# The order of GpSimd's queue in the first attention: the mask of a diagonal tile ahead of the addition of the tile before it

## The chip, the cores and the metric

One core of one Trainium2 chip runs the whole program. The time is device microseconds (us) of one execution. The engines have the short names of the profile: PE is TensorE (matmuls), PEld its weight loads, DVE is VectorE, ACT is ScalarE, POOL is GpSimd, SP is SyncE, which issues transfers.

## The reference, cut to what matters

Eight sublayers (four attentions or mixers, each with a feed-forward part) follow each other on a residual of 2048 tokens by 128 columns. The change lies in the first, `_L0_attn_ref`: causal attention of 16 heads of 64 columns, with one oddity: scores behind the diagonal are set to 0, not to minus infinity, so that they keep a weight of exp(0 - max).

```
q = einsum('hdk,bsd->bshk', W_Q, x) + b_Q        # k, v likewise
scores = einsum('bqhk,bphk->bhqp', q, k) / sqrt(64)
scores = where(causal, scores, 0.0)
z = einsum('bhqp,bphk->bqhk', softmax(scores), v)
attn_out = einsum('bqhk,hkd->bqd', z, W_O) + b_O
```

## The kernel before, in words

`l0_attention` (line 188) works on pairs of heads, eight of them, and in each pair on four blocks b of 512 queries. A block needs the key tiles k = 0 to 4b + 3 of 128 keys each; one pair (b, k) is an item, and a pair of heads has 4 + 8 + 12 + 16 = 40 of them, in the order of `items`. That makes 320 items or steps in all, numbered n (or s) through all pairs. The last four items of a block are diagonal: only some of its queries see the keys, so that these tiles shrink to 512, 384, 256 and 128 queries for each of the two heads (`width`), 1024, 768, 512 and 256 elements per partition.

One item takes these operations, each on its engine's own queue, tied by semaphores:

- TensorE, `qk` (lines 383 to 401): scores of keys by queries, L397, and the negative maximum of each query added by a second product, L400. They go to one of three slots of a PSUM ring, `ring`, which the preparation units share.
- ScalarE, `exps` (L503): the exponentials, into one of six buffers `prob`. It waits for `pv_done` and for the addition of item n - 6.
- GpSimd, for a diagonal item, a mask (`affine_select`, L606) on the first 128 queries of both heads, in place in `prob`; it waits for `exp_done`.
- TensorE, `pv` (lines 403 to 418, products on L416): values times probabilities, one step behind the scores. It waits for the mask of a diagonal item, for the exponentials of another.
- GpSimd, `add_up` (L576, and for block 0 a copy, L572): adds the tile to the sum of the block's tiles, from which TensorE makes the denominators (`den`, L427), three steps behind the block's last item.

At the first item of a block GpSimd has nothing to add. It does `weigh` (L555, L556) there instead, two products with `e0`, the weight of a masked score, which ScalarE computes at L524; they stand for all keys behind the diagonal. DVE adds them to the block's result (L704, `add_masked`) and to the denominators (L712), divides (L714, L720), and adds the projected block to the accumulator (L678).

TensorE's queue is written out by hand. A step s is `qk(s)`, then units `between[s]`, then `pv(s - 1)`, then the denominators if one is due, then units `behind_pv[s]`. The units of pairs 1 to 7 prepare the next pair while this one runs: the products for q and k (L439), v (L444), the part behind the diagonal (L450), and a second, cheaper product of queries and keys (L461) of which DVE takes the maxima (L667, L669). ScalarE moves q and k out of PSUM (L511, L513); DVE splits them (casts on L634, differences on L636) and takes v (L652). Three steps before a pair begins, TensorE turns the maxima (unit "row", L465), ScalarE copies them (L517), and SyncE lays them out as rows with six transfers (L627). `qk` of a pair's first item waits for these with `row_moved`. While the last pair runs there is nothing left to prepare.

GpSimd's loop over the steps, lines 602 to 612, is what changes: for each step its mask, if it is diagonal, then its addition or its weighing. `add_up` waits for `exp_done` of its own item, for its own mask, and for the addition before it.

After the loop comes a layernorm of the accumulated result in a block of its own (line 757), and then the other sublayers, each behind a barrier of all engines.

Of the kernel before, what the change touches and what calls it, by code (L numbers as in the profile page):

```python
# [187 lines left out]
def l0_attention(nc, X, K, W):  # L188
# [5 lines left out]
    items = [(b, k) for b in range(NB) for k in range(TPB * (b + 1))]  # L194
    NI = len(items)
    first_of = {b: items.index((b, 0)) for b in range(NB)}
    last_of = {b: items.index((b, TPB * (b + 1) - 1)) for b in range(NB)}
    NS = PAIRS * NI
    blocks = [(p, b) for p in range(PAIRS) for b in range(NB)]

    def width(n):
        b, k = items[n % NI]
        return min(BANK, (b + 1) * BANK - k * P)

    def diagonal(n):
        b, k = items[n % NI]
        return k >= TPB * b
# [22 lines left out]
    for p in range(PAIRS):  # L230
# [5 lines left out]
        for i, u in enumerate(preparing(p) if p else []):  # L236
            if p == 1:
                s = START + i * (NI - 4 - START) // PREP
            else:
                s = (p - 1) * NI + i * (NI - 6) // PREP  # L240
            if u[0] == "row":
                s = p * NI - 3
# [20 lines left out]
    with sublayer(nc) as sp:  # L263
# [92 lines left out]
        with nc.Block() as block:  # L356
            @block.tensor
            def _(pe):
# [71 lines left out]
                def unit(u):  # L430
# [14 lines left out]
                    elif kind == "suffix":  # L445
                        if p == 0:
                            pe.wait_ge(S["xsufT_ready"], NB)
                        for i in range(2):
                            b = 2 * u[2] + i
                            last = nc.tensor.matmul(ps[:, i * BANK:(i + 1) * BANK], wv[:, pair], xsufT[:, b * BANK:(b + 1) * BANK], start=True, stop=True)  # L450
                    elif kind == "max":
                        _, _, t, j = u
                        w = min(BANK, (t + 1) * P - j * BANK)
                        if p == 0 and (t, j) in ((0, 0), (NT // 2, 0)):
                            pe.wait_ge(S["mid_ready"], 4 if t else 2)
                        if p > 0 and (t, j) == (NT - 1, 0):
                            pe.wait_ge(S["mid_ready"], 4 * (p + 1))
                        for i, (qpart, kpart) in enumerate(((qhi, khi), (qhi, kmid), (qmid, khi))):
                            for h in range(2):
                                r = slice(h * DH, (h + 1) * DH)  # L460
                                last = nc.tensor.matmul(ps[:, h * BANK:h * BANK + w], qpart[r, t * P:(t + 1) * P], kpart[r, j * BANK:j * BANK + w],  # L461
                                                        start=(i == 0), stop=(i == 2))
                    elif kind in ("row", "part"):
                        pe.wait_ge(S["row_split"], 6 * (row_number(u) + 1))
                        last = nc.tensor.transpose(ps[0:6 * NT, 0:P], nparts[:, :, :, :].rearrange("p h i t -> p (h i t)"), K.ident[:, :])  # L465
                    elif kind == "e0":
                        b = u[2]
                        last = nc.tensor.matmul(ps[:, 0:BANK], halves3[:, :], negrow[:, p % 2, b * BANK:(b + 1) * BANK], start=True, stop=True)
                    else:
                        o = blocks.index((p, u[2]))  # L470
                        pe.wait_ge(S["z_ready"], o + 1)
                        for j in range(TPB):
                            last = nc.tensor.matmul(ps[:, j * P:(j + 1) * P], zT[:, o % 2, j * P:(j + 1) * P], wo[:, p, :], start=True, stop=True)
# [71 lines left out]
            @block.gpsimd  # L545
            def _(pool):
                def weigh(o):
                    p, b = blocks[o]
                    pool.wait_ge(S["e0_ready"], o + 1)
                    if o >= 2:  # L550
                        pool.wait_ge(S["z_read"], o - 1)
                        pool.wait_ge(S["den_read"], o - 1)
                    pool.wait_ge(S["dve_used"], used_to["suffix", p, b // 2])
                    cols = slice(b * BANK, (b + 1) * BANK)
                    nc.gpsimd.tensor_tensor(sufE[:, o % 2, :], sufT[:, p % 2, cols], e0[:, :], ALU.mult).then_inc(S["weighed"], 1)  # L555
                    nc.gpsimd.tensor_tensor(cntE[:, o % 2, :], behind[:, cols], e0[:, :], ALU.mult).then_inc(S["weighed"], 1)  # L556

                def add_up(n):
                    p, (b, k) = n // NI, items[n % NI]
                    o, w = blocks.index((p, b)), width(n)  # L560
                    pool.wait_ge(S["exp_done"], n + 1)
                    if diagonal(n):
                        pool.wait_ge(S["mask_done"], masks_to[n])
                    total = psum_of[:, o % 2, :].rearrange(two, h=2)
                    before = total
                    if k == 1:
                        if o >= 2:
                            pool.wait_ge(S["den_done"], o - 1)
                        if w == BANK:
                            before = prob[:, (n - 1) % PROBS, :].rearrange(two, h=2)  # L570
                        else:
                            nc.gpsimd.tensor_copy(psum_of[:, o % 2, :], prob[:, (n - 1) % PROBS, :]).then_inc(S["copied"], 1)  # L572
                            pool.wait_ge(S["copied"], p + 1)
                    else:
                        pool.wait_ge(S["summed"], adds_to[n] - 1)
                    nc.gpsimd.tensor_tensor(total[:, :, BANK - w:BANK], before[:, :, BANK - w:BANK], prob[:, n % PROBS, :].rearrange(two, h=2)[:, :, 0:w],  # L576
                                            ALU.add).then_inc(S["summed"], 1)

                nc.gpsimd.memset(later[:, NT - 1, :], 0.0).then_inc(S["cleared"], 1)
                nc.gpsimd.memset(ones3[:, :], 0.0).then_inc(S["set_up"], 1)  # L580
                nc.gpsimd.memset(halves3[:, :], 0.0).then_inc(S["set_up"], 1)
                pool.wait_ge(S["set_up"], 2)
                for h in range(2):
                    nc.gpsimd.memset(ones3[h * DH:h * DH + 3, :], 1.0).then_inc(S["set_up"], 1)
                    nc.gpsimd.memset(halves3[h * DH:h * DH + 3, h * DH:(h + 1) * DH], 1.0).then_inc(S["set_up"], 1)
                    pool.wait_ge(S["set_up"], 4 + 2 * h)
                pool.wait_ge(S["cleared"], 1)
                for i, t in enumerate(range(NT - 2, -1, -1)):
                    pool.wait_ge(S["x_ready"], NB - (t + 1) // TPB)
                    if i >= 1:  # L590
                        pool.wait_ge(S["later_step"], i)
                    nc.gpsimd.tensor_tensor(later[:, t, :], later[:, t + 1, :], x[:, t + 1, :], ALU.add).then_inc(S["later_step"], 1)
                pool.wait_ge(S["later_step"], NT - 1)
                nc.gpsimd.memset(negrow[:, :, :], 0.0).then_inc(S["neg_cleared"], 1)
                pool.wait_ge(S["acc_begun"], 1)
                for b in range(NB):
                    pool.wait_ge(S["set_up"], 6 + 2 * b)
                    nc.gpsimd.iota(spot, pattern=[[-1, BANK]], base=T - 1 - b * BANK, channel_multiplier=0).then_inc(S["set_up"], 1)
                    pool.wait_ge(S["set_up"], 7 + 2 * b)
                    nc.gpsimd.tensor_copy(behind[:, b * BANK:(b + 1) * BANK], spot).then_inc(S["set_up"], 1)  # L600

                for s in range(NS):
                    if diagonal(s):
                        pool.wait_ge(S["exp_done"], s + 1)
                        v = prob[:, s % PROBS, :].rearrange(two, h=2)[:, :, 0:P]
                        nc.gpsimd.affine_select(out=v, in_=v, compare_op=ALU.is_ge, fill=0.0, base=0, pattern=[[0, 2], [1, P]],  # L606
                                                channel_multiplier=-1).then_inc(S["mask_done"], 1)
                    b, k = items[s % NI]
                    if k:
                        add_up(s)  # L610
                    if k == 0:
                        weigh(blocks.index((s // NI, b)))

            @block.sync
            def _(sync):
# [2787 lines left out]
```

## Time and profile before

| | us |
|---|---|
| median of 3 runs | 3739.62 |
| lowest and highest run | 3737.28, 3740.67 |
| the profiled execution | 3737.84 |
| its span, first to last instruction | 3735.5 |
| TensorE's mean granted clock | 0.935 of full |
| PE, DVE, ACT, POOL busy (share of the span) | 85%, 64%, 47%, 50% |
| first attention, with its main loop | about 63 to 1113 |

The profile describes one execution. A row of its timeline says: start in us from the span's start, duration in us, engine, line, operation, tile written <- tiles read, shapes, how many instructions are merged in it, and in brackets how long the engine was idle before it and whose work ended that idle time. "issue" is idle time that nothing shown ended.

### The profile page before, as it was taken

The numbers are of one execution on the slowest core, as the hardware profiler recorded it, in microseconds if no ns is written. First come the engines' busy times: TensorE is split into PE (matmuls) and PEld (weight loads), VectorE is DVE, ScalarE is ACT, GpSimd is POOL, SyncE is SP. The second block draws the span as 40 slices with busy tenths as digits, with TensorE's granted clock in tenths as the row PEclk, the third lists the DMA queues.
The fourth block names the chain that finished last, engine by engine and source line by source line (L and its number), as shares of the span: only waits on it lengthen the run. The fifth ranks groups of instructions, "written<-read, shape, count | busy, mean of one in ns | idle before, by whom it ended". The sixth has DMA issues, their size and how long they took to land. (4 is left out here: it accounts for less than half of the span.)

```text
span 3735.5 us, 52239 instructions
## 1 busy us (share of the span) xinstructions
PE 3164.6 (85%) x19641; PEld 1725.9 (46%) x19641; DVE 2382.3 (64%) x3808; ACT 1741.6 (47%) x2873; POOL 1884.6 (50%) x1355
## 2 busy tenths in 40 slices
PE   5999999999977798949997998677678777897998
PEld 3333333333323498922223333455447456445665
DVE  6876877777624698852114444999876676687112
ACT  2223333333335476748892223767366465233332
POOL 3567777777782587743122443555553442355000
PEclk9999999999998899979998999788799999897899
DMA  1000000000000000000001001000000100000000
GB/s 44 1 1 1 1 1 1 1 1 1 1 1 26 1 1 2 1 5 2 1 2 54 0 0 40 10 1 1 3 1 7 36 1 8 31 6 10 37 0 11
DMA packets 23511, 33.26 MB, mean 9 GB/s; under 512 B 9530, under 2 KB 19492, under 8 KB 22308
## 3 DMA queue, kind: packets, MB, share of 16 engines
q1 hardware_dynamic: 23268, 30.02, 2.5%
q8 instruction: 153, 2.51, 0.3%
q14 instruction: 90, 0.74, 0.1%
HBM read 28.24 MB, written 1.05 MB: 8 GB/s over the span
## 5 line engine op out<-in xcount | busy, mean ns | idle before, releaser
L576 POOL TENSOR_TENSOR prob_sum<-prob_sum,prob 128x1024 f32<-128x1024 f32 (+3 forms) x264 | 527.6, 1998 | 138.4 <-ACT prob L503 116.6
L503 ACT ACTIVATE prob<-ring 128x1024 f32<-128x1024 f32 (+1 forms) x320 | 287.0, 897 | 650.8 <-PE ring L400 650.8
L669 DVE TENSOR_REDUCE bank_max<-ring 128x2 f32<-128x1024 f32 (+2 forms) x320 | 334.6, 1057 | 58.4 <-PE ring L461 52.5
L416 PE MATMUL outs<-prob,v 128*64 128x512 f32 (+3 forms) x1280 | 304.7, 554 | 20.3 <-POOL prob L606 20.3
L397 PE MATMUL ring<-q,k 64*128 64x512 f32 (+3 forms) x1280 | 313.6, 567 | 7.7 <-issue 3.9
L1457 ACT ACTIVATE prob<-scores 128x1024 f32<-128x1024 f32 (+3 forms) x320 | 266.3, 894 | 42.7 <-PE scores L1397 42.5
L1024 POOL TENSOR_TENSOR all_sums<-sim_tile 128x1024 f32<-128x1024 f32 x128 | 248.0, 1968 | 60.6 <-DVE picked L1108 36.2
L1142 PE MATMUL weights<-diag_rz,picked 128*128 128x128 f32 x2048 | 243.2, 280 | 38.6 <-ACT diag_rz L1052 23.3
L1142 PEld LDWEIGHTS weights<-diag_rz,picked 128*128 128x128 f32 x2048 | 237.3, 195 | 43.4 <-ACT diag_rz L1052 23.8
L1848 POOL TENSOR_TENSOR hidden<-hidden,weight_rows 128x512 f32<-128x512 f32 x108 | 135.5, 1269 | 175.1 <-DVE hidden L1876 89.2
L1471 POOL TENSOR_TENSOR prob<-prob,causal_k 128x256 f32<-128x256 f32 x128 | 91.1, 738 | 220.2 <-ACT prob L1457 220.0
L2093 PE MATMUL y<-wo_gated,prods 128*128 128x128 f32 x512 | 108.2, 349 | 100.6 <-DVE prods L2198 100.6
L1046 ACT ACTIVATE all_exps<-all_sums,neg_best 128x512 f32<-128x512 f32 x256 | 170.5, 681 | 28.0 <-DVE picked L1108 22.6
L397 PEld LDWEIGHTS ring<-q,k 64*128 64x128 f32 x1280 | 101.7, 185 | 168.4 <-issue 114.5
L1108 DVE SCALAR_TENSOR_TENSOR picked<-all_sums,best,all_exps 128x512 f32<-128x512 f32 x256 | 176.6, 735 | 3.2 <-PE weights L1142 2.1
L1872 DVE TENSOR_TENSOR silu<-sigmoid,gate 128x512 f32<-128x512 f32 (+1 forms) x108 | 74.1, 686 | 153.5 <-ACT sigmoid L1811 153.5
L1660 DVE SCALAR_TENSOR_TENSOR X<-y,expert_weights,X 128x128 f32<-128x128 f32 x128 | 36.0, 344 | 207.6 <-PE y L1627 207.6
L1811 ACT ACTIVATE sigmoid<-gate 128x512 f32<-128x512 f32 (+1 forms) x108 | 64.3, 596 | 221.6 <-PE up L1752 221.6
L2439 POOL TENSOR_TENSOR prob<-prob,rden 128x1536 f32<-128x1536 f32 x32 | 88.1, 2752 | 155.2 <-DVE rden L2563 155.2
L1650 ACT ACTIVATE hidden<-gate,b 128x512 f32<-128x512 f32 x128 | 88.0, 687 | 151.8 <-PE gate L1617 151.6
L1413 PE MATMUL outs<-prob,v_and_ones 128*32 128x512 f32 (+3 forms) x1280 | 151.0, 544 | 1.2 <-POOL prob L1471 1.1
L2093 PEld LDWEIGHTS y<-wo_gated,prods 128*128 128x128 f32 x512 | 93.5, 257 | 125.3 <-DVE prods L2198 119.7
(509 smaller groups left out, 7446.0 us busy)
## 6 DMA issues: line engine op xcount, KB each, us to landing
rope_tables<-const_xpos SPq DMA_DIRECT2D x2, 2048.0 KB, 7.2
w_all<-in_L_ffn_W SPq DMA_DIRECT2D x2, 2048.0 KB, 11.3
taps_of_channel<-in_l_taps SPq DMA_DIRECT2D x1, 2048.0 KB, 7.5
w_all<-in_L_ffn_Wd SPq DMA_DIRECT2D x1, 1728.0 KB, 15.9
w_all<-in_L_ffn_Wg SPq DMA_DIRECT2D x1, 1584.0 KB, 6.9
w_all<-in_L_ffn_Wu SPq DMA_DIRECT2D x1, 1584.0 KB, 10.8
wqkv<-in_L_ffn_wqkv SPq DMA_DIRECT2D x2, 768.0 KB, 8.8
X<-in_L_attn_resid_pre SPq DMA_DIRECT2D x1, 1024.0 KB, 4.9
```

The lines of the kernel that those rows point to most:

```text
L397: nc.tensor.matmul(ps[:, h * BANK:h * BANK + w], k32[r, p % 2, k * P:(k + 1) * P], q32[r, p % 2, cols], start=True, stop=False)
L416: last = nc.tensor.matmul(psZ[r, BANK - w:BANK], V[:, p % 2, k, r], prob[:, n % PROBS, h * BANK:h * BANK + w], start=(k == 0), stop=(k == ...
L503: nc.scalar.activation(prob[:, n % PROBS, :].rearrange(two, h=2)[:, :, 0:w], ring(("qk", n)).rearrange(two, h=2)[:, :, 0:w], ACT.Exp).then ...
L576: nc.gpsimd.tensor_tensor(total[:, :, BANK - w:BANK], before[:, :, BANK - w:BANK], prob[:, n % PROBS, :].rearrange(two, h=2)[:, :, 0:w], A ...
L669: nc.vector.tensor_reduce(bmax[:, :, t, j], both[:, :, 0:w], axis=AX_X, op=ALU.max).then_inc(S["dve_used"], 1)
L1024: nc.gpsimd.tensor_tensor(sums[:, n % RING, :].rearrange("p (i j) -> p i j", j=NK), bcast(simt[:, u % 2, h, :].unsqueeze(2), [P, NK, NK]), ...
L1046: nc.scalar.activation(psE[:, m % RING, :], sums[:, n % RING, i * BANK:(i + 1) * BANK], ACT.Exp, bias=nmax[:, u % 2, h:h + 1]).then_inc(S[ ...
L1108: nc.vector.scalar_tensor_tensor(out=picked[:, n % RING, half], in0=sums[:, n % RING, half], scalar=best[:, u % 2, h, TOP - 1:TOP], in1=ps ...
L1142: last = nc.tensor.matmul(psW[:, u % 2, e // TPB, (e % TPB) * P:(e % TPB + 1) * P], picked[:, n % RING, e * P:(e + 1) * P], diag[:, n % RI ...
L1413: last = nc.tensor.matmul(psO[g * Q:(g + 1) * Q, BANK - w:BANK], V[:, t, g, :], prob[:, n % RING, g % 2 * BANK:g % 2 * BANK + w], start=(t ...
L1457: nc.scalar.activation(prob[:, n % RING, :].rearrange(two, j=2)[:, :, 0:w], psS[:, n % 3, :].rearrange(two, j=2)[:, :, 0:w], ACT.Exp, scal ...
L2093: last = nc.tensor.matmul(psY[:, b, j * D:(j + 1) * D], prod[:, i, t * P:(t + 1) * P], wog[i // 2][:, u, :], start=(u == 0 and j == 0 and ...
```

## The change

The loop runs one step more. At each step the mask of step s comes first, if s is diagonal, and then the addition or the weighing of step s - 1, where it was that of step s. Nothing else is touched: not the masks, not the additions, not what they wait for.

```diff
-                for s in range(NS):
-                    if diagonal(s):
+                for s in range(NS + 1):
+                    if s < NS and diagonal(s):
                         pool.wait_ge(S["exp_done"], s + 1)
                         v = prob[:, s % PROBS, :].rearrange(two, h=2)[:, :, 0:P]
                         nc.gpsimd.affine_select(out=v, in_=v, compare_op=ALU.is_ge, fill=0.0, base=0, pattern=[[0, 2], [1, P]],
                                                 channel_multiplier=-1).then_inc(S["mask_done"], 1)
-                    b, k = items[s % NI]
-                    if k:
-                        add_up(s)
-                    if k == 0:
-                        weigh(blocks.index((s // NI, b)))
+                    if s:
+                        b, k = items[(s - 1) % NI]
+                        if k:
+                            add_up(s - 1)
+                        else:
+                            weigh(blocks.index(((s - 1) // NI, b)))
```

## Rows read from the trace of the kernel before

**Rows 1.** The page: busy time of each engine over the span.

```profile
PE 3164.6 (85%) x19641; PEld 1725.9 (46%) x19641; DVE 2382.3 (64%) x3808; ACT 1741.6 (47%) x2873; POOL 1884.6 (50%) x1355
```

**Rows 2.** First attention: stretch, length, busy PE, PEld, DVE, ACT, POOL; clock, DMA.

```profile
63.00:1110.00 1047.00, 1006.12 (x5942) 379.40 (x5940) 740.62 (x850) 338.06 (x392) 744.55 (x488) 0.99 0.00 1
```

**Rows 3.** Waits in that stretch: engine and line, whom it waited for, total, times, longest.

```profile
PEld outs L416 <- POOL prob L606: 36.6, 37, 1.6
...
PE outs L416 <- POOL prob L606: 20.3, 25, 1.2
...
PE dens L427 <- POOL prob_sum L576: 0.4, 1, 0.4
```

**Rows 4.** Timeline at the end of pair 3: TensorE, then SyncE's issues.

```profile
614.83 0.31 PE L465 MATMUL ring<-ident,neg_max_parts 128*96 128x128 f32 x1
...
617.36 0.87 PE L416 MATMUL outs<-prob,v 128*64 128x384 f32 x4 [0.47 <-POOL prob L606]
...
619.67 0.65 PE L416 MATMUL outs<-prob,v 128*64 128x256 f32 x4 [0.97 <-POOL prob L606]
621.30 1.13 PE L397 MATMUL ring<-q,k 64*128 64x512 f32 x4 [0.98 <-issue]
...
615.92 4.16 SPq L627 DMA_DIRECT2D neg_max_rows<-neg_max_partsT  x6
```

**Rows 5.** Timeline of TensorE where the last pair begins.

```profile
1006.30 1.13 PE L397 MATMUL ring<-q,k 64*128 64x512 f32 x4 [0.46 <-issue]
```

**Rows 6.** Timeline of GpSimd at the end of pair 3.

```profile
611.74 2.35 POOL L576 TENSOR_TENSOR prob_sum<-prob_sum,prob 128x1024 f32<-128x1024 f32 x1 [0.76 <-ACT prob L503]
614.04 0.41 POOL L606 TENSOR_SCALAR_AFFINE_SELECT prob<-prob 128x256 f32<-128x256 f32 x1
614.59 2.35 POOL L576 TENSOR_TENSOR prob_sum<-prob_sum,prob 128x1024 f32<-128x1024 f32 x1
616.90 0.41 POOL L606 TENSOR_SCALAR_AFFINE_SELECT prob<-prob 128x256 f32<-128x256 f32 x1
617.44 1.81 POOL L576 TENSOR_TENSOR prob_sum<-prob_sum,prob 128x768 f32<-128x768 f32 x1
619.21 0.41 POOL L606 TENSOR_SCALAR_AFFINE_SELECT prob<-prob 128x256 f32<-128x256 f32 x1
```

**Rows 7.** Timeline of the last pair: GpSimd, then TensorE, then ScalarE.

```profile
1046.98 12.76 POOL L576 TENSOR_TENSOR prob_sum<-prob_sum,prob 128x1024 f32<-128x1024 f32 x5 [0.91 <-ACT prob L503]
...
1068.91 1.27 POOL L555 TENSOR_TENSOR suffix_weighed<-suffixT,exp_masked 128x512 f32<-128x512 f32 x1 [1.03 <-ACT exp_masked L524]
...
1073.88 25.10 POOL L576 TENSOR_TENSOR prob_sum<-prob_sum,prob 128x1024 f32<-128x1024 f32 x10
...
1106.39 0.72 POOL L576 TENSOR_TENSOR prob_sum<-prob_sum,prob 128x256 f32<-128x256 f32 x1
...
1099.39 1.08 PE L416 MATMUL outs<-prob,v 128*64 128x512 f32 x4 [1.06 <-POOL prob L606]
...
1107.17 1.08 PE L427 MATMUL dens<-prob_sum,ones 128*64 128x512 f32 x4 [0.42 <-POOL prob_sum L576]
...
1057.30 1.02 ACT L503 ACTIVATE prob<-ring 128x1024 f32<-128x1024 f32 x1 [1.26 <-PE ring L400]
...
1096.36 1.02 ACT L503 ACTIVATE prob<-ring 128x1024 f32<-128x1024 f32 x1 [1.26 <-PE ring L400]
```

**Rows 8.** Timeline: GpSimd at two places, then DVE and TensorE in pair 4's block 0.

```profile
580.67 1.27 POOL L556 TENSOR_TENSOR behind_weighed<-resid,exp_masked 128x512 f32<-128x512 f32 x1
...
627.53 2.24 POOL L556 TENSOR_TENSOR behind_weighed<-resid,exp_masked 128x512 f32<-128x512 f32 x1
...
626.47 2.17 DVE L636 TENSOR_TENSOR q_mid<-q,q_hi 128x1024 bf16<-128x1024 f32 x1
...
638.82 2.34 DVE L652 TENSOR_TENSOR v<-ring,bv 128x1024 f32<-128x1024 f32 x2
...
640.16 1.13 PE L397 MATMUL ring<-q,k 64*128 64x512 f32 x4
```

## The prediction, made before the changed kernel was built

> **What bounds the kernel now.** I read the page, then the stretch of the first attention, then TensorE's waits, then the order of events around the diagonal tiles. The change touches one loop of GpSimd in the first attention, which is 1047 of the 3735.5 us [rows 1, 2]. There TensorE is busy 1006.1 us, GpSimd 744.6 us: TensorE has 41 us of idle time, no more. The waits [rows 3] say what part belongs to the masks: the array stood still 20.3 us, in 25 pieces, until a mask (L606) was done. The 36.6 us under PEld are weight loads that came late, and part of them lies behind matmuls that still ran, so they are not added. 20.3 us is the prize if every one of these waits went and nothing took its place.
>
> I call a step n = 40p + i (pair p from 0, item i); items of block b end in four diagonal tiles d0 to d3 with 1024, 768, 512 and 256 elements per partition. A listing of TensorE's timeline shows where the 25 pieces lie. Fourteen are the same two, d1 and d2 of block 3, in each of pairs 0 to 6 (0.47 and 0.97 us in pair 3 [rows 4]); they make 10.0 us. The other eleven, 10.3 us, lie in the last pair.
>
> **What follows the waits in pairs 0 to 6.** After the second one, TensorE stops again: 0.98 us "issue" before the first scores of the next pair, at 621.30 [rows 4], 0.46 us at the last border, at 1006.30 [rows 5]; over the seven borders these idles are 0.62, 0.46, 0.49, 0.98, 0.47, 0.46 and 0.46 us. qk() waits there for `row_moved`, six transfers of the maxima. Their chain is the transposition at 614.83, ScalarE's copy, then six issues from 615.92, 4.16 us long, ending at 620.08; the scores start 1.2 us later, as a landing would have it. This chain begins ahead of the waits for masks 157 and 158 and holds none of them. So what the masks give back before 621.30 is lost in front of 621.30: of the 10.0 us nothing can be gained, whatever the masks do.
>
> **The change, part by part.** No instruction is added or removed: 128 masks, 288 additions, 32 pairs of weighings (L555, L556) and 8 copies remain. What moves is the order: mask n now stands ahead of addition n-1, and with it ahead of everything that needs only exp n-1. Neither SP nor any DMA queue is touched. The new wait is the point: at the first diagonal tile of a block GpSimd now stands at `exp_done` with addition n-1 ready and undone behind it. Behind that stand the next mask, the additions and, at block 0, the weighing.
>
> *Block 3, pairs 0 to 6.* Before: addition 155 ran from 611.74 while the exponential of 156 was being made, mask 156 at 614.04, addition 156 (2.35), mask 157 at 616.90, addition 157 (1.81), mask 158 at 619.21 [rows 6]. After: GpSimd idles from the end of addition 154 to 614.0, mask 156 at the same 614.04, addition 155 (also 2.35), so mask 157 again at 616.9; then addition 156 instead of 157 lies ahead of mask 158, 2.35 - 1.81 = 0.54 us more. The wait for d1 stays 0.47; that for d2 grows from 0.97 to 1.5. TensorE has 0.46 to 0.98 us of idle time behind it, so each border moves by 0.54 minus its idle time, where that is positive: 0.08 + 0.05 + 0.07 + 0.08 + 0.08, together 0.36 us; 0.28 without the last, which counts with the last pair. The masks of blocks 1 and 2 in pairs 1 to 6 end, all down the timeline, 1.3 us or more before their PV product begins, and come up to 0.54 us later by the same rule: nothing, as long as that margin stands; without it 0.54 each.
>
> *Block 0, pairs 1 to 7.* Mask n+1 now comes ahead of weighing n, and the weighing (1.27 + 1.27 undisturbed) some 3 us later. DVE adds its result only after the four PV products of the block, over 10 us later. The additions come up to one step later; the denominators' products are three steps behind, and the exponentials wait for addition n-6. Nobody in the trace waits for an addition but one denominator, 0.4 us [rows 3]. Nothing.
>
> *The last pair.* Here no preparation for a next pair lies between steps, and TensorE would make a full step in 2.28 us (an exponential of 1.02 us and 1.26 us of ScalarE's idle time before it, at 1096.36 [rows 7]) while an addition takes 25.10/10 = 2.51. GpSimd is the bound. The end shows it: the last denominator starts at 1107.17 when addition 319 ends at 1107.11, and the remaining chain of reciprocals and projection runs behind it. GpSimd's work is the same after the change, so only its idle time counts. From 1046.98, where it last waited for an exponential, to the end it is idle once, 1.03 us in front of the weighing at 1068.91. After the change it runs out of additions before d0: in block 2 at 1046.98 + 12.76 - 2.55 = 1057.2, and exp 300 ends at 1058.32, 1.1 us idle; in block 3 at 1098.94 - 2.51 = 1096.4, exp 316 ends at 1097.38, 0.9 us. The idle 1.03 at the weighing is used up by the first of these. So the end moves by 1.1 + 0.9 - 1.0 = +1.0 us, less what TensorE arrives earlier, since there masks do come earlier. Its waits for masks there are about 1 us each (1.06 at 1099.39 [rows 7]); those that go are mostly handed back when it runs up to the next mask, so I put its lead at exp 316 at 0.5, half of one. Sum for the last pair +0.5; the bounds are -1.0 (TensorE's lead 1 us larger and GpSimd's idle time unchanged from now) and +2 (GpSimd idle 1 us more in blocks 0 and 1, no lead).
>
> **Sum**: +0.3 + 0.5 = +0.8 us on the profiled execution, 3737.84 (span 3735.5 plus 2.3 around it), 3738.6. The median of the three runs stands 1.8 above it, so 3739.62 + 0.8, about 3740.4.
>
> **A rule weighed against a row.** DVE and GpSimd disturb each other in block 0: L556 takes 2.24 us at 627.53 where it takes 1.27 at 580.67, and DVE's q_mid at 626.47, which began 0.2 us after GpSimd's L555, takes 2.17 us [rows 8]. The pattern is strict alternation: each ends when the other has ended plus its own short time. So one operation set elsewhere on GpSimd's queue can cost DVE its whole length or nothing; rival 2 prices it. The Trainium skill, SBUF — State Buffer, "Who interferes with whom", says that only the port pair shared by these two is contended, and as an exclusive lock, which speaks against any reordering beside DVE's busiest stretch: by it alone the sum could take rival 2's worst case, where by my reading of the rows it takes nothing. The trace agrees with the lock in these rows.
>
> **Rivals.**
> 1. *The prize is paid in full* (faster): all 20.3 us return, 3719. Against it: the landing at the border, which no mask precedes, and GpSimd's total in the last pair. Half of it, the last pair alone, would be 10.3 us, 3729. It would need the end to hang on TensorE, but 1107.17 hangs on addition 319. Chance of either 0.04.
> 2. *Port traffic in block 0* (slower). DVE's casts and differences of q and k run from 625.74 on and end 638.8, when V's first half is read (638.82, 1.17 us of the 2.34); TensorE's scores at 640.16 need the ring slot that this frees at 640.0 [rows 8]. If the new order put one more full operation of GpSimd (a copy or addition, 1.0 to 2.35 us) in front of a DVE operation there, the scores would come later by that less 0.2, in seven pairs: 6 to 15 us, up to 3755. It decides from 0.2 us of delay on; past 0.2% from 1.3 us. Against it: addition 159 falls before the casts, and the weighing moves from q_mid's first half to k_hi, leaving q_mid at 626.47 free; by the alternation I find the chain ending 1 us earlier, which TensorE, busy then, doesn't use. Chance 0.04.
> 3. *It changes nothing in effect*: GpSimd is never late enough for the new place to matter anywhere, no wait grows either, and the time is 3739.6. For it: blocks 1 and 2. Against it: 0.54 us at d2 of block 3, which follows from two durations. It can't be told from my forecast by the time, only by the waits; chance 0.12, and 0.80 for the forecast.
>
> **How the numbers follow.** A measurement of this kernel tells about 0.2%, 7.5 us, from no change. The forecast, with its bounds -1 and +2.5, and case 3, plus the spread of the runs (3737.3 to 3740.7) and TensorE's clock, which need not fall in the same places, make 3735 to 3745; the two rivals outside it hold 0.08. Faster by over 7.5 us 0.04, slower 0.04, same 0.92.
>
> **What would show it.** Right: the PE idle before d1 of block 3 still near 0.47, before d2 near 1.5, the idle "issue" at the borders down to 0 to 0.4, and the scores of each pair's start 1.2 us behind the end of the last issue; an idle of GpSimd before the masks of d0 where now there is none; TensorE's waits for masks falling in the last pair only, and addition 319 still the releaser of the last denominator, its time within 1 us. Wrong: the first attention shorter by 5 us or more, scores at a border starting earlier relative to the transposition, or DVE's chain of casts past the scores at the third step of block 0.

## The result and the profile after

Twenty runs of each on the same chips: 3746.26 us median after (3735.93 to 3751.51), 3737.32 before (3731.78 to 3741.43). The ratio is 1.002, its 95% interval [1.0014, 1.0026], so the change costs some 7.5 us (the medians lie 8.9 us apart). The profiled execution took 3742.66 us, its span is 3740.4. The runs after lie 15.6 us apart, those before 9.7.

The waits of the stretch from 63 to 1110 us (who waited for whom, total, times, longest) first show that the order did change: GpSimd now stands still for exponentials ahead of its masks (166.9 us, 64.6 before), and TensorE's wait for masks is hardly shorter than in [rows 3], 18.6 for 20.3 us. Its wait for DVE's maxima (L461) has grown from 2.5 us to 8.6.

```profile
POOL prob L606 <- ACT prob L503: 166.9, 59, 18.7
...
PE outs L416 <- POOL prob L606: 18.6, 25, 1.5
...
PE ring L461 <- DVE bank_max L670: 8.6, 18, 0.6
...
PE dens L427 <- POOL prob_sum L576: 1.7, 1, 1.7
```

The end of pair 3, timeline of TensorE, GpSimd and SyncE, the counterpart of [rows 4] and [rows 6]:

```profile
616.50 0.87 PE L416 MATMUL outs<-prob,v 128*64 128x384 f32 x4 [0.26 <-POOL prob L606]
...
619.19 0.65 PE L416 MATMUL outs<-prob,v 128*64 128x256 f32 x4 [1.34 <-POOL prob L606]
620.48 1.13 PE L397 MATMUL ring<-q,k 64*128 64x512 f32 x4 [0.65 <-issue]
...
613.36 0.41 POOL L606 TENSOR_SCALAR_AFFINE_SELECT prob<-prob 128x256 f32<-128x256 f32 x1 [3.04 <-ACT prob L503]
613.74 2.35 POOL L576 TENSOR_TENSOR prob_sum<-prob_sum,prob 128x1024 f32<-128x1024 f32 x1
616.04 0.41 POOL L606 TENSOR_SCALAR_AFFINE_SELECT prob<-prob 128x256 f32<-128x256 f32 x1
616.42 2.35 POOL L576 TENSOR_TENSOR prob_sum<-prob_sum,prob 128x1024 f32<-128x1024 f32 x1
618.72 0.41 POOL L606 TENSOR_SCALAR_AFFINE_SELECT prob<-prob 128x256 f32<-128x256 f32 x1
...
615.27 4.00 SPq L628 DMA_DIRECT2D neg_max_rows<-neg_max_partsT  x6
```

GpSimd's new idle time, 3.04 us ahead of mask d0, is there; behind it an addition starts 0.38 us after the mask just ahead of it began, where in [rows 6] it took 0.55. The waits at d1 and d2 are 0.26 and 1.34 us, and the scores of the next pair still start 1.2 us behind the last issue (615.27 + 4.00 + 1.21). The idle time at the border adds up to 2.25 us here, 2.42 before, but more of it now lies in one piece.

Where the time went is shown by where pairs begin (first exponential of a pair, L503, from the timeline). Before: 129.41 us for pair 1, 128.35 and 128.85 for 2 and 3, 128.33 for 4 to 6. After: 129.67, 128.73, 129.06, **129.97**, 128.70, 128.71. Two things are in it. Some 0.37 us more, seen undisturbed in pairs 2, 5 and 6; in all of pairs 1 to 6 the second item of block 2 comes that much later than before. And 1.27 more in pair 4. The latter is TensorE's clock. Two stretches of 10 us around a border (from:to, length, busy PE, PEld, DVE, ACT, POOL, granted clock as a share of 2.4 GHz, DMA):

```profile
746.00:756.00 10.00, 8.50 (x32) 2.92 (x29) 1.07 (x2) 3.01 (x4) 6.65 (x7) 0.83 0.01 2
875.00:885.00 10.00, 7.95 (x38) 3.08 (x37) 1.38 (x2) 3.75 (x6) 7.62 (x9) 1.00 0.01 2
```

and TensorE's timeline in the first of them:

```profile
748.25 1.11 PE L416 MATMUL outs<-prob,v 128*64 128x256 f32 x4 [1.34 <-POOL prob L606]
749.29 2.08 PE L397 MATMUL ring<-q,k 64*128 64x512 f32 x4
```

Behind the wait of 1.34 us the same four products take 1.11 us instead of 0.65, and the next four 2.08 instead of 1.13: for a short while TensorE runs at 1.2 GHz, not 2.4. In this one execution that happened at two of the seven borders (0.83 also at 230:240); in the one before at one.

The 0.37 us: GpSimd, DVE, then TensorE at the end of block 1 of pair 3.

```profile
536.77 1.27 POOL L576 TENSOR_TENSOR prob_sum<-prob_sum,prob 128x512 f32<-128x512 f32 x1
...
537.44 1.14 DVE L721 TENSOR_TENSOR zT<-z_sum,den_sum 128x512 f32<-128x512 f32 x1
...
539.78 0.39 PE L461 MATMUL ring<-k_hi,q_hi 64*128 64x512 bf16 x2 [0.54 <-DVE bank_max L670]
```

and the same three instructions in the kernel before:

```profile
535.34 1.27 POOL L576 TENSOR_TENSOR prob_sum<-prob_sum,prob 128x512 f32<-128x512 f32 x1
...
538.47 0.77 DVE L720 TENSOR_TENSOR zT<-z_sum,den_sum 128x512 f32<-128x512 f32 x1
...
540.44 0.39 PE L461 MATMUL ring<-k_hi,q_hi 64*128 64x512 bf16 x2 [0.17 <-DVE bank_max L669]
```

L720 (now L721) reads two operands from SBUF. Before, GpSimd's addition of d2 (535.34 to 536.61) was long over when it began; now that addition runs from 536.77 to 538.04, across L721's start at 537.44. L721 takes 0.37 us longer, the maximum behind it ends that much later, and TensorE waits that much longer for the ring slot. The same row reads 1.14 or 1.15 us in each of pairs 1 to 6, and 0.77 in all six before.

The last pair, the counterpart of [rows 7]:

```profile
1058.76 0.41 POOL L606 TENSOR_SCALAR_AFFINE_SELECT prob<-prob 128x256 f32<-128x256 f32 x1 [1.15 <-ACT prob L503]
...
1096.97 0.41 POOL L606 TENSOR_SCALAR_AFFINE_SELECT prob<-prob 128x256 f32<-128x256 f32 x1 [0.65 <-ACT prob L503]
...
1106.28 0.72 POOL L576 TENSOR_TENSOR prob_sum<-prob_sum,prob 128x256 f32<-128x256 f32 x1 [0.17 <-POOL prob_sum L576]
...
1107.06 1.97 PE L427 MATMUL dens<-prob_sum,ones 128*64 128x512 f32 x4 [1.69 <-POOL prob_sum L576]
```

From its first exponential (1009.24) to the end of addition 319 (1107.00) it takes 97.76 us, 99.44 before (1007.68 to 1107.12): 1.7 us less, although GpSimd idles ahead of both masks of d0 as forecast. From its own first exponential to there, the attention of this execution is 0.9 us longer than before: 2.6 us lost in pairs 0 to 6, 1.7 won in the last. It began 1.0 us earlier, which is why it ends at the same time. The 4.9 us by which the span is longer come behind it, in layers where nothing has changed; the part behind the attention differs by up to 10 us among the profiles here (2623.7 to 2634.2), changed or not. One profile's span can't tell a cost of 7.5 us; the pairs' lengths and the medians can.

### The profile page after: what moved, and what is told of

It reads as the page before. It is cut to its first block and busy times, and to the rows that moved or that the text cites. A ratio compares the mean times of both kernels' runs of the same rounds, so it can differ in the third digit from the quotient of the medians.

```text
span 3740.4 us, 52208 instructions
## 1 busy us (share of the span) xinstructions
PE 3164.3 (85%) x19610; PEld 1730.3 (46%) x19641; DVE 2378.2 (64%) x3808; ACT 1741.5 (47%) x2873; POOL 1869.8 (50%) x1355
## 5 line engine op out<-in xcount | busy, mean ns | idle before, releaser
L503 ACT ACTIVATE prob<-ring 128x1024 f32<-128x1024 f32 (+1 forms) x320 | 287.0, 897 | 645.2 <-PE ring L400 643.2
L416 PE MATMUL outs<-prob,v 128*64 128x512 f32 (+3 forms) x1280 | 305.4, 556 | 18.6 <-POOL prob L606 18.6
```

What stands on the lines that cost most here:

```text
L416: last = nc.tensor.matmul(psZ[r, BANK - w:BANK], V[:, p % 2, k, r], prob[:, n % PROBS, h * BANK:h * BANK + w], start=(k == 0), stop=(k == ...
L503: nc.scalar.activation(prob[:, n % PROBS, :].rearrange(two, h=2)[:, :, 0:w], ring(("qk", n)).rearrange(two, h=2)[:, :, 0:w], ACT.Exp).then ...
```

## The experiments

Each was timed against the kernel before on its own chip. First the theory that falls of the clock are what costs (the clock theory), against that of a fixed cost somewhere (the plain theory).

**1. The changed kernel again**, unaltered.

> The changed kernel once more, unaltered. Two theories of the 0.2% that it is slower. Clock theory: the idle time in front of d1 and d2 of block 3 in pairs 0 to 6, now 0.26 and 1.33 us with 0.3 us more at the border, lets TensorE's granted clock fall to 1.2 GHz at some of the seven borders, more often than before, at about 1.5 us each; expected +5 to +10 us over before, with a wide spread, and a lowered clock at one or more borders of this profile, at other borders than in the first profile. Plain theory: a fixed cost somewhere; expected the same +8 us with the spread of before.

1.0012 [1.0002, 1.0021], 3742.85 us (before: 3738.06). The clock fell at three borders, the two of the first profile (ahead of pair 1, 230:240, and ahead of pair 5, 752:762, both 0.83) and one other (361:371 reads 0.66). The cost is there again. The expected size, +5 to +10, was just missed (+4.8 between the medians). The wide spread that was expected isn't there: these 11 runs lie 9.1 us apart, the 33 before 12.3.

**2. The new order in the last pair alone.**

```diff
+                for s in range(NS + 1):
+                    late = NS - NI
+                    if s < NS and diagonal(s):
+                        mask(s)
+                    if s < late:
+                        total_up(s)
+                    elif s > late:
+                        total_up(s - 1)
```

(The edit is cut to its main lines, as are those below. `mask(s)` is the mask of step s, `total_up(s)` its addition or its weighing.)

> The new order in the last pair alone, the old one in pairs 0 to 6. Clock theory: within 3 us of before, since no border has changed, and about 7 us faster than the changed kernel. Plain theory with the cost in the last pair or behind it: +5 to +10 us over before.

0.9996 [0.9987, 1.0005], 3735.89 us. The last pair is not the cost; it takes 97.71 us, 1.7 less than before, as in the changed kernel.

**3. The new order in pairs 0 to 6 alone**, the mirror of 2.

> The new order in pairs 0 to 6, the old one in the last pair. Clock theory: +5 to +10 us over before with a wide spread, as the changed kernel. Plain theory with the cost in the last pair: within 3 us of before.

1.0021 [1.0012, 1.003], 3746.66 us. All of the cost, and the last pair's gain missing (99.98 us). In its profile the clock fell at four borders, three of which read:

```profile
361.00:371.00 10.00, 7.96 (x33) 2.94 (x31) 0.00 (x0) 2.88 (x4) 7.65 (x9) 0.83 0.02 4
493.00:503.00 10.00, 8.27 (x26) 2.94 (x24) 0.06 (x1) 2.62 (x4) 5.98 (x7) 0.66 0.02 3
625.00:635.00 10.00, 7.84 (x24) 2.86 (x25) 1.21 (x2) 3.01 (x4) 5.70 (x7) 0.83 0.02 3
```

**4. The wait filled with products that are thrown away.**

```diff
+                    more = 3 if n % NI == NI - 1 and p < PAIRS - 1 else 0
+                    for again in range(more, -1, -1):
                         for h in range(2):
...
-                            nc.tensor.matmul(..., start=True, stop=False)
+                            nc.tensor.matmul(..., start=True, stop=again > 0)
```

> The changed kernel, with the first products of the last item's scores in pairs 0 to 6 made four times instead of once (the first three are overwritten): about 1 us more of matmuls, which lies in the 1.33 us for which TensorE waits there for the mask of d2. Clock theory: TensorE's clock no longer falls at the borders, the time is within 3 us of before, 5 us or more under the changed kernel. Plain theory: the same time as the changed kernel, or more by up to 7 us.

0.9996 [0.9987, 1.0005], 3737.72 us: 5.1 us under run 1 on the same chip, by adding work. Each border has sixteen products on L399 where there were four, the wait at d2 is down from 1.33 to 0.66 us, and the clock stays up at all seven borders:

```profile
615.79 1.16 PE L399 MATMUL ring<-q,k 64*128 64x128 f32 x16
...
617.67 0.65 PE L418 MATMUL outs<-prob,v 128*64 128x256 f32 x4 [0.66 <-POOL prob L608]
```

```profile
360.00:370.00 10.00, 9.29 (x34) 3.59 (x37) 4.28 (x5) 4.62 (x7) 5.87 (x8) 1.00 0.00 1
617.00:627.00 10.00, 8.53 (x33) 3.39 (x33) 3.51 (x5) 4.83 (x6) 5.51 (x9) 1.00 0.01 3
746.00:756.00 10.00, 8.88 (x35) 3.39 (x33) 3.81 (x5) 4.83 (x6) 5.88 (x9) 1.00 0.01 1
```

Nothing else has changed against run 1, so this is the run that shows that the falls of the clock cost the time, and that idle time ahead of them brings them on. It doesn't tell the longest piece from the sum of the pieces, since both became smaller. Pairs 2 to 6 take 128.69 to 129.05 us, with the 0.37.

**5. No waits for masks, one long wait at the border.** The old order, but in block 3 of pairs 0 to 6:

```diff
+                    if s < NS - NI and s % NI == NI - 4:
+                        for n in range(s, s + 4):
+                            mask(n)
```

> The old order everywhere, but in block 3 of pairs 0 to 6 all four masks stand ahead of the four additions. TensorE then has no wait for a mask there; the first scores of the next pair still wait for the transfers of the maxima, now in one piece of some 1.9 us (0.46 + 0.97 + 0.46). Theory of the landing: no pair gets shorter, 128.3 us each where the clock stays up. Clock theory: one piece of 1.9 us lowers TensorE's clock at least as often as the changed kernel's 1.33 us did, so +3 to +10 us over before. Rival (the masks' waits are what is paid): 10 us faster than before.

1.0029 [1.002, 1.0039], 3751.14 us (before: 3740.72): the slowest kernel of the study is the one whose masks are never waited for. TensorE's timeline at the border of pair 3 has all the idle time in one piece, and the landing where it was:

```profile
621.30 0.65 PE L416 MATMUL outs<-prob,v 128*64 128x256 f32 x4
624.32 2.08 PE L397 MATMUL ring<-q,k 64*128 64x512 f32 x4 [2.37 <-issue]
```

The clock fell at all seven borders, three of which read:

```profile
360.00:370.00 10.00, 7.82 (x34) 2.95 (x32) 0.00 (x0) 2.93 (x4) 7.27 (x7) 0.83 0.02 4
621.00:631.00 10.00, 7.54 (x24) 2.60 (x26) 0.00 (x0) 1.83 (x3) 7.06 (x7) 0.66 0.02 4
881.00:891.00 10.00, 7.83 (x34) 3.04 (x36) 0.00 (x0) 2.47 (x4) 7.29 (x8) 0.83 0.01 2
```

and pairs 2 to 6 take 130.04 to 130.23 us, mostly 1.9 more than the 128.33 before. The next scores start 1.2 us behind the end of the last issue (619.12 + 3.98), as before: the landing sets the border, whatever the masks do. The 128.3 us of a pair with its clock up can't be read off, as no pair kept it. The idle time at a border is 2.0 to 2.5 us in all, little more than the 1.9 to 2.4 of the kernel before, but in one piece, and the clock falls each time. The rival, 10 us faster, is out by 20.

**6. Four masks first, and the transfers of the maxima one step earlier**, with the new order in the last pair.

```diff
-                s = p * NI - 3
+                s = p * NI - 4
```

> All four masks of block 3 ahead of its additions in pairs 0 to 6, the transposition of the maxima and its six transfers one step (2.28 us) earlier, and the changed kernel's order in the last pair. Theory of the landing: both causes of idle time at the border go, 1.9 us in each of seven pairs, 13 us, and the last pair gives 1.7 more; with no idle time left the clock stays up at the borders: 13 to 18 us faster than before, 3720 to 3725. Rival (something else waits at the border, such as the exponentials' buffers or GpSimd's four late additions): under 5 us faster.

1.0003 [0.9994, 1.0012], 3741.22 us: a miss. The border gained what was forecast, 1.8 us, but in most pairs by the fourth step of the next pair it was gone: the four additions after the masks ran into DVE's casts, masks 200 and 201 came late, and TensorE waited for both. GpSimd, then TensorE:

```profile
752.35 1.50 POOL L576 TENSOR_TENSOR prob_sum<-prob_sum,prob 128x256 f32<-128x256 f32 x1 [0.17 <-POOL prob_sum L576]
753.81 0.92 POOL L605 TENSOR_SCALAR_AFFINE_SELECT prob<-prob 128x256 f32<-128x256 f32 x1
...
754.88 1.08 PE L416 MATMUL outs<-prob,v 128*64 128x512 f32 x4 [0.36 <-POOL prob L605]
...
760.01 0.87 PE L416 MATMUL outs<-prob,v 128*64 128x384 f32 x4 [1.40 <-POOL prob L605]
```

That is the rival's second guess, and the place that the prediction's slower rival named. The last pair lost too: its first mask stood behind the late additions, TensorE waited 4.17 us for it, and the pair took 102.57 us instead of 97.7.

**7. The transfers one step earlier, the old order everywhere.**

> The old order everywhere, and the transposition of the maxima with its six transfers one step earlier. Theory of the landing: only the idle time behind the second mask's wait goes, 0.46 us or a little more in each of seven pairs, 3 to 4 us faster than before; the waits of 0.46 and 0.97 us for masks stay and now count. Rival (the landing never was the bound): the same time as before.

0.9982 [0.9973, 0.9991], 3735.45 us. Each of pairs 1 to 6 takes 127.80 us, 0.53 less, which makes 3.2 us; the rest of the 5 us is within the interval. The clock fell once, ahead of pair 1, behind an idle piece that the earlier step brings with it: there TensorE comes to the transposition before DVE has the maxima.

```profile
224.72 0.29 PE L465 MATMUL ring<-ident,neg_max_parts 128*96 128x128 f32 x1 [1.86 <-DVE neg_max_parts L702]
```

**8. The changed kernel with the old order in block 1 of pairs 1 to 6.**

> The changed kernel with the old order in block 1 of pairs 1 to 6. In the changed kernel each of these pairs is 0.37 us longer also where the clock stays up, since DVE's L720, with two operands in SBUF, falls on an addition of GpSimd (1.14 us where it took 0.77). Port theory: L720 is back to 0.77 us there and a pair to 128.35 us, 2 us in all. Clock theory for the rest: it stays, so 2 us under the changed kernel and still 3 to 8 over before. Rival (the 0.37 us comes from the late mask at the border): pairs stay at 128.7.

1.0004 [0.9994, 1.0014], 3744.37 us against 3740.72. DVE's L730 (once L720) is back at 0.77:

```profile
539.66 0.77 DVE L730 TENSOR_TENSOR zT<-z_sum,den_sum 128x512 f32<-128x512 f32 x1
```

And the step from the first to the second item of block 2, which in the changed kernel was 0.36 us longer, is as before. Pairs 2 to 6 are still 129.0 or 130.2, not the 128.35 expected: the clock fell at six of seven borders, and what is left over 128.35 lies in the steps right at the borders. So the port's share is shown, by the row and the step; its 2 us can't be read off the medians, since the interval of this run holds no cost at all as well as the smallest that was expected.

**9 to 12. Can it be faster than both?** All with the transfers one step earlier.

> In pairs 0 to 6 block 3 goes mask d0, mask d1, addition d0, masks d2 and d3, then the other additions, so that GpSimd's additions end some 2.5 us earlier than with four masks first and before DVE's casts of the next pair; block 0 and the last pair in the changed kernel's order, blocks 1 and 2 in the old one; the transfers of the maxima one step earlier. Theory (the 1.8 us that the four-masks kernel gained at each border were lost again in block 0 to its late additions): a pair takes 127.0 us or less where the clock stays up, some 10 us faster than before in all, and the clock falls at one border at most. Rival (block 0 loses it whatever stands in front): a pair stays at 127.8 or above.

0.9981 [0.9972, 0.999], 3732.73 us (before: 3739.21); pairs 127.33, a gain of 1.0 each and no loss in block 0, d2 waits 1.03. 0.3 us a pair were missed, and with them the 10 us. The pair lies between the theory's 127.0 and the rival's 127.8.

> The old order in pairs 0 to 6, the changed kernel's order in the last pair alone, the transfers of the maxima one step earlier. The two gains should add, 0.53 us in each of seven pairs and 1.7 us in the last: 127.8 us a pair, 5 to 6 us faster than before. If the last pair's gain hung on the border's idle time it would be gone: 3.7 us.

0.9991 [0.9982, 1.0], 3733.53 us. Pairs 127.80, the last 97.75: the gains add in the profile. The ratio doesn't show it; its interval reaches to no change.

> As the two-by-two kernel, but in block 3 of pairs 0 to 6 the mask of d2 comes ahead of the addition of d0 too (masks d0, d1, d2, addition d0, mask d3, the rest). TensorE then has no wait for d2 (1.03 us in the two-by-two kernel), and GpSimd's additions end some 1 us later than there and 1 us earlier than with four masks first. If that is early enough for block 0, a pair takes 126.5 us, 6 us less in all than two by two; if the casts of q already collide with the last additions, part of it is lost again in block 0, 127 to 128.4 us a pair. By what two by two and four masks first gave (127.33 and 128.43) I expect the second, about 127.3.

0.9981 [0.9972, 0.9989], 3732.96 us. Pairs 126.5 to 127.2, some 0.5 us shorter than two by two, yet the time is the same. The profile shows where it went: the last pair takes 100.86 us for 97.93, because its first mask stands behind three late additions. TensorE, then the stretch around it:

```profile
1003.98 1.16 PE L416 MATMUL outs<-prob,v 128*64 128x512 f32 x4 [2.78 <-POOL prob L605]
...
1000.00:1010.00 10.00, 7.22 (x35) 2.58 (x34) 1.47 (x3) 2.46 (x5) 9.01 (x10) 0.83 0.01 2
```

> As the three-and-one kernel, but the transposition of the maxima stays at its old step for the first of the seven borders. There, in pair 0, TensorE came to it 1.86 us before DVE had the maxima, and pair 0 took 167.9 us against 165.3 before. Expected: pair 0 back at 165 to 165.5 us, the other pairs unchanged at 126.8, 2 to 3 us under the three-and-one kernel, 3730, 0.25% under before. Rival (the 2.6 us are falls of the clock that would come anyway): pair 0 stays at 167 to 168.

0.9981 [0.9972, 0.999], 3733.53 us (before: 3740.06). Pair 0 is at 163.95 us, but the first border then waits in one piece of 2.29 us, the clock falls behind it, and pair 1 takes 129.42. No gain over run 11 is shown. Nor is it shown that pair 0 gained by the later step: in the profiles of before and of run 2, whose code for pair 0 is the same, it took 165.27 and 162.52 us. The last pair is long again, 101.20 us.

Runs 9, 11 and 12 are faster than both kernels, by 0.19% against before. Run 7, with no mask moved, has 0.18%: that the order of the masks adds to the earlier transfers is shown by no time.

The borders at which the clock fell, by TensorE's longest idle piece there (one uninterrupted idle time) and by all its idle pieces together, read from the profiles; each profile has seven borders:

| order at the borders | longest piece, us | all pieces, us | falls, of borders |
|---|---|---|---|
| filled (4) | 0.7 | 1.2 to 1.6 | 0 of 7 |
| old, transfers early (7, 10), pairs 2 to 7 | 0.97 | 1.4 | 0 of 12 |
| two by two, transfers early (9), pairs 2 to 7 | 1.03 | 1.0 | 0 of 6 |
| old (before, 2) | 0.97 | 1.9 to 2.4 | 1 + 2 of 14 |
| changed (first profile, 1, 3, 8) | 1.33 | 1.9 to 2.5 | 2 + 3 + 4 + 6 of 28 |
| transfers early, ahead of pair 1 (6, 7, 9, 10, 11) | 1.86 | | 5 of 5 |
| masks first (5) | 2.0 to 2.5 | 2.0 to 2.5 | 7 of 7 |

Old, changed and masks first have about the same idle time in all and differ in its longest piece. Three of 14 against 15 of 28 could alone still be chance (1 in 17, an estimate from these counts); the times of runs 3, 4 and 5 carry the reading. The second and the fourth row have the same longest piece and differ in the sum; 0 of 12 and 3 of 14 are too few to say that the sum doesn't count. Run 12 has one border with a single piece of 1.43 us, and no fall.

## Why the prediction was right or wrong

Forecast was no change, +0.8 us and 3740.4 in a range of 3735 to 3745. Measured is a ratio of 1.002 [1.0014, 1.0026]. That is slower by about what I had called the limit of telling; the median of 3746.26 lies 1.3 us above the range, and the range stood on a median of three runs that is 2.3 us above that of all twenty before. The direction of the sum was right and its size was not: the two mechanisms that made the cost were priced at nothing, and a gain of 1.7 us that I had not found hid part of it. Run 1's 3742.85 lies inside the range, and that is luck: losses and gain that were not in the sum nearly cancel there.

**The prize.** "Of the 10.0 us nothing can be gained, whatever the masks do": right. Run 5 takes every wait for a mask away and no pair is shorter; run 7 moves the transfers alone and every pair is.

**Block 3, pairs 0 to 6.** Right to 0.2 us in its rows (d2 1.34 for 1.5; d1 0.26 for 0.47); both are shorter by the 0.17 us explained under the last pair. The step that failed is the next one: "each border moves by 0.54 minus its idle time", 0.36 us in all. It took idle time on TensorE as free as long as a later wait absorbs it. It isn't: gathered into a longer piece it lowers the clock behind it more often, at 1.3 us (pair 4 after) to 1.9 us (run 5) a time; the one that read 0.66 in run 1 made pairs 1 and 2 together 3.9 us longer than in the first profile. My text had the clock only as a word in the range. Its size: fifteen of 28 borders in the four profiles of the new order against three of 14 in the old makes some 2 more falls a run, 3 to 4 us; run 4 against run 1 gives 5.1; and of the 10.8 between runs 2 and 3, 6.9 are left when the last pair's 1.7 and the port's 2.2 are taken off. With 11 runs of each, these agree to a few us, no closer.

**Blocks 1 and 2: "nothing, as long as that margin stands".** The masks' margin stood. But not only TensorE can lose by a moved addition: 0.37 us in each of six pairs, 2.2 us, through DVE's L720. I had looked for the port only in block 0. There I had found DVE's chain ending earlier, and nothing came of it; no step of block 0 is longer in the pairs after, the clock aside. The slower rival had the right mechanism, the wrong place and too high a price.

**The last pair.** +0.5 was forecast, -1.7 came. The idle times of GpSimd ahead of d0 in blocks 2 and 3 are as worked out, 1.15 and 0.65 for 1.1 and 0.9 less the lead. Missing was a term: an addition behind its own mask began 0.55 us after the mask began, and one behind another tile's mask 0.38. Sixteen times 0.17 is 2.7 us on the engine that bounds the pair; four additions of d3 now follow an addition and wait the 0.17 instead, which leaves some 2.0. By stretch, 0.5 us were won behind the point where my working began (1046.98, now 1047.35) and 1.2 ahead of it, in blocks 0 to 2, where I had put no gain. Runs 2 and 3 show that the gain comes with the new order of this pair; how it divides was read from one profile of each kernel, not tested.

**Sum**: -1.7 for the last pair, +2.2 for the port, +3 to +7 for the clock, together +3.5 to +7.5, where the two sessions measured +4.5 and +7.5 by their ratios (+4.8 and +8.9 between the medians). What in the first session lies above the middle of this stays open.

## What to carry to other kernels

A wait that another wait absorbs is free only while TensorE's idle time stays in small pieces: look at the longest piece as well as at the sum. Before moving an operation on GpSimd, see what DVE runs at the new place, above all operations with two operands in SBUF, and who waits for it. And where a wait ends on a transfer, move the transfer first: one number in its schedule gave more than any order of the masks.

## What the runs showed of the hardware

- TensorE's granted clock fell to 1.2 GHz at seven borders of seven where the longest idle piece was 2.0 to 2.5 us, at five of five with 1.86, at 15 of 28 with 1.33, at three of 26 with 0.97, and at none of seven with 0.7; products of 1.13 us then took 2.08. The Trainium skill, TensorE: Matmul & The Clock Gate, "A second HAM failure mode: psum-queue depth-cycling", says of another kernel that short idle times between groups of products, when frequent enough, make the clock oscillate, and that the cost of throttling and warming up again is paid between the bursts. These rows agree that short idle times can do it and that the products behind them pay; here a single place in each 128 us was enough. Twelve products thrown away at each border (run 4) were enough to prevent it.
- A DVE operation with two operands in SBUF took 1.14 us for 0.77 when an addition of GpSimd had begun before it. The Trainium skill, SBUF — State Buffer, "Who interferes with whom", says that a DVE instruction with two inputs in SBUF contends with a GpSimd instruction that reads SBUF; the trace agrees.
- GpSimd started an addition that waits for the mask just before it 0.17 us later than one that doesn't (0.55 against 0.38 us from the mask's start), and additions that wait for the addition before them show an idle time of 0.17 us.
